# Residual rows added by TensorE before the closing norm of the second cross attention

### What is the reference?

```python
x = tgt + _mha(tgt, tgt, tgt, ..., tgt_mask)
x = _layernorm(x, g1, be1)
x = x + _mha(x, memory, memory, ...)      # ends with out @ ow + ob
x = _layernorm(x, g2, be2)                # the norm that the change touches
x = x + (jax.nn.relu(x @ w1 + b1) @ w2 + b2)
x = _layernorm(x, g3, be3)
```

### What does the change do?

In the second cross attention (`residual=True`) the fillers ahead of the last slice of Wo's product are replaced by one matmul per row tile, with the f32 identity as the stationary operand and `y` as the moving one, into `ps_y`. Where `close_and_feed` has a closing norm, the VectorE adds are left out, the statistics read `ps_y`, the centred rows are written back to `ps_y`, and the last step writes `y`. On ScalarE the root of row tile 0 now stands between W1's and W2's first split. Unused arguments (`side`, `fill`) are taken out of the norm.

```diff
--- before.py
+++ after.py
@@ -937,7 +937,7 @@
 
 
 def attention(nc, const, tag, k_parts, q_parts, values, queries, wo, bias, y, masked=False, ahead=None, probs=8, pairs=4, feed=None,
-              pair_above=False, heads=4, side=None, fill=(), quads=None, vectors=None, keys=None, after=None, ending=None, values_bias=None):
+              pair_above=False, heads=4, side=None, fill=(), quads=None, vectors=None, keys=None, after=None, ending=None, values_bias=None, residual=False):
 
 
 
@@ -1549,7 +1549,11 @@
 
             while len(wo_done) < KT * tiles:
                 k, r = divmod(len(wo_done), tiles)
-                if APART and (k, r) == (KT - 1, 0):
+                if residual and (k, r) == (KT - 1, 0):
+                    pe.wait_ge(biased, 1)
+                    for row in range(tiles):
+                        nc.tensor.matmul(ps_y[:, row, :], const["ident"][:], y[:, row, :], start=False, stop=False, skip_group_check=True)
+                elif APART and (k, r) == (KT - 1, 0):
                     keep_busy(nc, const, ps_t[:, 0, :], 4 * tiles - 1)
                 mm = wo_product(k, r)
             mm.then_inc(y_ready, 1)
@@ -1863,7 +1867,8 @@
 
     def row_stats(self, dve, y, r):
         nc = self.nc
-        dve.wait_ge(self.rows_ready, r + 1)
+        if self.rows_ready:
+            dve.wait_ge(self.rows_ready, r + 1)
         if r == 1:
             self.invert(dve, 0)
         nc.vector.bn_stats(self.stats[:, r, :], y[:, r, :]).then_inc(self.stats_done, 1)
@@ -1871,31 +1876,27 @@
         nc.vector.memset(self.pace[:, r], 0.0)
         nc.vector.bn_aggr(self.mv[:, r, :], self.stats[:, r, :]).then_inc(self.var_done, 1)
 
-    def vector(self, dve, y, side=None, fill=(0, 0)):
+    def vector(self, dve, rows, y):
         nc = self.nc
         dve.wait_ge(self.loaded, 32)
         dve.wait_ge(self.var_done, self.tiles)
         for r in range(self.tiles):
-            nc.vector.scalar_tensor_tensor(out=y[:, r, :], in0=y[:, r, :], scalar=self.mv[:, r, 0:1], in1=self.g_row,
+            nc.vector.scalar_tensor_tensor(out=rows[:, r, :], in0=rows[:, r, :], scalar=self.mv[:, r, 0:1], in1=self.g_row,
                                            op0=ALU.subtract, op1=ALU.mult).then_inc(self.centred, 1)
             if r == 1:
                 self.invert(dve, 1)
-                if side:
-                    side.vector(dve, fill[0])
             dve.wait_ge(self.rstd_done, r + 1)
             dve.wait_ge(self.centred, r + 1)
-            nc.vector.scalar_tensor_tensor(out=y[:, r, :], in0=y[:, r, :], scalar=self.rstd[:, r:r + 1], in1=self.s_row[:],
+            nc.vector.scalar_tensor_tensor(out=y[:, r, :], in0=rows[:, r, :], scalar=self.rstd[:, r:r + 1], in1=self.s_row[:],
                                            op0=ALU.mult, op1=ALU.add).then_inc(self.done, 1)
-        if side:
-            side.vector(dve, fill[1])
 
     def scalar_start(self, act):
 
         act.wait_ge(self.eps_set, 1)
         self.nc.scalar.activation(self.warm[:], self.eps[:, 0:1], ACT.Sqrt)
 
-    def scalar(self, act):
-        for r in range(self.tiles):
+    def scalar(self, act, part=None):
+        for r in range(self.tiles) if part is None else [part]:
             act.wait_ge(self.eps_set, 1)
             act.wait_ge(self.var_done, r + 1)
             self.nc.scalar.activation(self.std[:, r:r + 1], self.mv[:, r, 1:2], ACT.Sqrt, bias=self.eps[:, 0:1]).then_inc(self.std_done, 1)
@@ -1905,10 +1906,11 @@
 
 
 
-    def __init__(self, nc, core, const, y, tiles, norm):
+    def __init__(self, nc, core, const, y, tiles, norm, added=False):
+        self.added = added
         self.nc, self.y, self.tiles, self.ps_y = nc, y, tiles, const["ps_y"]
         self.y_done = core.sem("close_y_done")
-        self.norm = RowNorm(nc, core, "close_norm", norm, self.y_done, tiles) if norm else None
+        self.norm = RowNorm(nc, core, "close_norm", norm, None if added else self.y_done, tiles) if norm else None
         self.done = self.norm.done if norm else self.y_done
 
     def scalar(self, act):
@@ -1916,15 +1918,17 @@
             self.norm.scalar_start(act)
             self.norm.scalar(act)
 
-    def vector(self, dve, side=None, fill=(0, 0)):
+    def vector(self, dve):
         if self.norm:
             self.norm.vector_start(dve)
+        rows = self.ps_y if self.added else self.y
         for r in range(self.tiles):
-            self.nc.vector.tensor_tensor(self.y[:, r, :], self.ps_y[:, r, :], self.y[:, r, :], ALU.add).then_inc(self.y_done, 1)
+            if not self.added:
+                self.nc.vector.tensor_tensor(self.y[:, r, :], self.ps_y[:, r, :], self.y[:, r, :], ALU.add).then_inc(self.y_done, 1)
             if self.norm:
-                self.norm.row_stats(dve, self.y, r)
+                self.norm.row_stats(dve, rows, r)
         if self.norm:
-            self.norm.vector(dve, self.y, side, fill)
+            self.norm.vector(dve, rows, self.y)
 
 
 def close_attention(nc, const, tag, y, tiles, norm, side=None, fill=(0, 0), keys=None):
@@ -2012,7 +2016,7 @@
         h_done = core.sem("h_done")
         h_used = core.sem("h_used")
         y_done = core.sem("y_done")
-        closing = Closing(nc, core, const, y, tiles, closing_norm)
+        closing = Closing(nc, core, const, y, tiles, closing_norm, added=bool(closing_norm))
         last_vectors = NormVectors(nc, stack, f"{tag}_norm", *norm, loaded=core.sem("norm_loaded")) if norm else None
         row_norm = RowNorm(nc, core, "norm", last_vectors, y_done, tiles) if norm else None
         block = stack.enter_context(nc.Block())
@@ -2104,14 +2108,21 @@
 
         @block.scalar
         def _(act):
-            def split(i):
-                for n, done, used in ((2 * i, w1_hi_done, h_ready), (2 * i + 1, w2_hi_done, h_used)):
+            def split(i, which=slice(None)):
+                for n, done, used in ((2 * i, w1_hi_done, h_ready), (2 * i + 1, w2_hi_done, h_used))[which]:
                     act.wait_ge(feed.loaded[n % STAGES], (n // STAGES + 1) * 16)
                     wait_from(act, used, (i - SLOTS + 1) * PER_PIECE)
                     nc.scalar.activation(split_parts(n)[0], feed.place(n), ACT.Copy).then_inc(done, 1)
 
-            split(0)
-            closing.scalar(act)
+            if closing_norm:
+                split(0, slice(0, 1))
+                closing.norm.scalar_start(act)
+                closing.norm.scalar(act, 0)
+                split(0, slice(1, 2))
+                closing.norm.scalar(act, 1)
+            else:
+                split(0)
+                closing.scalar(act)
             for k in range(KT):
                 act.wait_ge(x_turned, k + 1)
                 nc.scalar.activation(xT_hi[:, k, :], ps_x[:, k % 2, 0:W], ACT.Copy).then_inc(x_hi_done, 1)
@@ -2159,7 +2170,7 @@
                 if norm:
                     row_norm.row_stats(dve, y, r)
             if norm:
-                row_norm.vector(dve, y)
+                row_norm.vector(dve, y, y)
 
         @block.gpsimd
         def _(pool):
@@ -2341,7 +2352,7 @@
 
             with joined(f"2{tag}", t["w1"], t["w2"]), ExitStack() as shared:
                 vectors = NormVectors(nc, shared, f"ff1{tag}_close", t["g2"], t["be2"], rows[0][:, OWN_TILES, :])
-                attention(nc, const, f"attn2{tag}", k2, q2, values, OWN, t["ca_ow"], t["ca_ob"], own, probs=4, pairs=3, feed=const["feed"], vectors=vectors, keys=keys, after=ACT.Sqrt,
+                attention(nc, const, f"attn2{tag}", k2, q2, values, OWN, t["ca_ow"], t["ca_ob"], own, probs=4, pairs=3, residual=True, feed=const["feed"], vectors=vectors, keys=keys, after=ACT.Sqrt,
                           ending=ending, values_bias=const["values_bias"] if ending else None)
                 close_and_feed(nc, const, f"ff1{tag}", vectors, own, OWN_TILES, t["b1"], t["b2"],
                                ACT.Relu, (t["g3"], t["be3"]), out, out_stored)
```

### Where does the old version spend its time?

How to read it: one execution, slowest core, us unless ns; L and a number is a source line. 1 busy time by engine, 2 the same in 40 slices (tenths; PEclk the granted TensorE clock), 3 DMA queues, 4 the chain that set the end, 5 groups by cost and what they waited for, 6 DMA issues and landing times. The chain is left out here.

```text
span 801.1 us, 11912 instructions; the slowest of 8 cores (792.3 to 801.1 us)
## 1 busy us (share of the span) xinstructions
PE 750.4 (94%) x4592; PEld 508.4 (63%) x4592; DVE 449.6 (56%) x656; ACT 382.5 (48%) x718; POOL 409.9 (51%) x234
## 2 busy tenths in 40 slices
PE   6999999999999999998999999899899999998994
PEld 4788887754444444444899697566665666554883
DVE  2345532777887887755543222654487686315653
ACT  3522421126666666675654331454424656764651
POOL 3501010627988778762555292756243577883550
PEclk9999999999999999999999999999999999999998
DMA  7999799741244421301745066552798173002720
GB/s 185 249 268 230 184 209 253 161 94 38 59 92 94 95 55 40 106 2 45 232 134 179 16 188 162 127 155 50 166 234 178 42 165 106 2 1 67 211 79 29
DMA packets 55545, 99.75 MB, mean 125 GB/s; under 512 B 5430, under 2 KB 30902, under 8 KB 52406
## 3 DMA queue, kind: packets, MB, share of 16 engines
q1 hardware_dynamic: 55484, 98.95, 49.8%
HBM read 76.45 MB, written 22.28 MB: 123 GB/s over the span
## 5 line engine op out<-in xcount | busy, mean ns | idle before, releaser
L1185 POOL TENSOR_TENSOR attn_pair<-attn_prob 128x768 f32<-128x768 f32 (+1 forms) x95 | 193.4, 2044 | 101.7 <-ACT attn_prob L1575 83.7
L1575 ACT ACTIVATE attn_prob<-attn_ps_t 128x384 f32<-128x384 f32 (+1 forms) x384 | 181.2, 523 | 107.1 <-PE attn_ps_t L1400 103.7
L1663 DVE TENSOR_REDUCE attn_mx<-sums 128x1 f32<-128x1024 f32 x132 | 157.9, 1217 | 54.5 <-PE sums L1348 53.8
L1400 PEld LDWEIGHTS attn_ps_t<-attn_early_q_st,attn_early_k_st 99*128 99x128 f32 x512 | 79.6, 188 | 95.5 <-ACT attn_prob L1575 79.8
L1400 PE MATMUL attn_ps_t<-attn_early_q_st,attn_early_k_st 99*128 99x384 f32 (+1 forms) x512 | 135.8, 356 | 3.5 <-ACT attn_prob L1575 2.8
L1348 PE MATMUL sums<-attn_early_k_st,attn_early_q_st 96*128 96x512 f32 x264 | 83.2, 404 | 1.5 <-DVE attn_mx L1663 1.4
L2151 DVE TENSOR_TENSOR ff_h_lo<-ff_h,ff_h_hi 128x384 fp32r<-128x384 f32 (+1 forms) x32 | 36.9, 1154 | 52.4 <-ACT ff_h L2125 52.4
L874 DVE SCALAR_TENSOR_TENSOR ctx_t_lo<-ctx_ps_y,columns,ctx_t_hi 128x512 fp32r<-128x512 f32 (+1 forms) x36 | 26.2, 735 | 70.1 <-ACT ctx_t_hi L835 70.1
L298 POOL MEMSET attn_early_k_st<- 3x4096 f32 (+2 forms) x7 | 21.6, 3085 | 82.1 <-DVE ctx_t_lo L874 76.0
L2173 POOL TENSOR_TENSOR ff_w_lo<-feed_attn,ff_w_hi 128x1024 fp32r<-128x1024 f32 x16 | 41.7, 2606 | 42.3 <-ACT ff_w_hi L2111 39.1
L835 ACT ACTIVATE ctx_t_hi<-ctx_ps_y,columns 128x512 fp32r<-128x512 f32 (+1 forms) x36 | 24.0, 676 | 73.9 <-DMA k_lo<-ctx_t_lo 39.1
(11 more groups left out here) (287 smaller groups left out, 1505.5 us busy)
## 6 DMA issues: line engine op xcount, KB each, us to landing
attn_early_k_st<-k_hi SPq DMA_DIRECT2D x64, 256.0 KB, 7.5
k_hi<-ctx_t_hi SPq DMA_DIRECT2D x32, 256.0 KB, 8.2
k_lo<-ctx_t_lo SPq DMA_DIRECT2D x32, 256.0 KB, 9.6
attn_early_k_st<-k_lo SPq DMA_DIRECT2D x32, 256.0 KB, 7.6
feed_attn<-in_L_xattn_W SPq DMA_DIRECT2D x16, 512.0 KB, 6.9
feed_attn<-in_L_xattn_w SPq DMA_DIRECT2D x16, 512.0 KB, 4.5
piece_stage<-in_ctx SPq DMA_DIRECT2D x8, 512.0 KB, 5.0
ctx_x<-in_ctx SPq DMA_DIRECT2D x3, 1024.0 KB, 10.6
```

The source lines that it names most:

```text
L1185: ops.tensor_tensor(pair[:, pair_slot(n), :], prob[:, slot_of(u, 2 * p), :], prob[:, slot_of(u, 2 * p + 1), :], ALU.add).then_inc(done, 1)
L1400: mm = nc.tensor.matmul(to, k_slot(slot)[0:ROWS, g, k * P:(k + 1) * P], q_st[0:ROWS, slot, g * queries:(g + 1) * queries], start=True, sto ...
L1575: nc.scalar.activation(prob[:, slot_of(u, k), j * BANK:(j + 1) * BANK], ps_t[:, j, 0:BANK], ACT.Exp, scale=SCALE).then_inc(exp_done, 1)
L1663: nc.vector.reduce_max(mx[:, u % 2, n:n + 1], tile, AX.X).then_inc(s_done, 1)
```

### What were the times without the change?

| what | value |
|---|---|
| median of three runs | 803.25 us |
| the profiled execution's own time | 803.15 us |
| its span on the slowest core (core 2) | 801.1 us |
| spans of the eight cores | 792.3 to 801.1 us |
| TensorE busy over the span | 750.4 us (94%) |
| VectorE, ScalarE, GpSimd busy | 449.6, 382.5, 409.9 us |
| TensorE busy from 730.4 to 737.0 us | 4.37 us (fillers and one transpose) |
| VectorE busy from 730.4 to 737.0 us | 6.01 us |
| granted clock from 715 to 789.4 us | 1.00 |

### What was expected?

The prediction took the serial closing before the last feed-forward to set the end. Removed adds save 0.73 and some 0.3 us, 1.0 us together; all else costs nothing, giving 802.2 us, range 800.7 to 803.9 us.

### Did it help?

The kernel needs nearly the same time, 0.37% less.

The changed kernel took 801.45 us (median of 20 runs) beside 804.0 us for the kernel before (20 runs); the ratio is 0.9963, with a 95% interval of 0.9946 to 0.9979. So it is faster, by 1.7 to 4.3 us of 804 and well within 2%, and the predicted 802.2 us with its range of 800.7 to 803.9 us holds the measured median. In the ratio the gain is about three times the forecast one. Runs in which one die was slowed down are left out of every ratio and mean here, but not out of the medians, so a ratio is not quite the quotient of its two medians.

A forecast was written before the change was run, and what follows sets the result against it.

The forecast's parts named there:

- W2's first split: ScalarE in the closing: it ends some 0.3 us later, long before its consumer, so that costs nothing.
- a serial chain: Closing ahead of the last feed-forward: TensorE has only filler there, so what is saved ends the kernel earlier.
- The sum of the adds: VectorE in the closing: removing the first add saves 0.73 us, the second some 0.3 us, 1.0 us in all.
- The place of the root: ScalarE in the closing: the gain holds only with row 0's root before W2's split; behind both, it waits to 732.47.
- PSUM reads: Closing norm on VectorE: reading PSUM instead of SBUF costs nothing, 0.1 us at worst.
- The identity products: TensorE before Wo's last product: two f32 products take 0.9 or 1.8 us and fit the 1.84 us filler gap.
- The way to a slower kernel: Identity products on TensorE: at four times the transposes' pace, 3.5 us, Wo's last product starts 1.7 us late; 804.0 us.
- the clock: TensorE: as it stays occupied, no change of clock was expected.

### Why was the prediction right in kind and too small by the first measurement?

**The main cause.** The two adds on VectorE lay on a serial chain that every engine waited for, between the last product of the cross attention and the first of the feed-forward. Without them the closing stage, from the norm's first memset on VectorE to the first product of the feed-forward, takes 8.89 us instead of 9.84 us on every core whose clock held. That is 0.95 us, and behind the stage nothing gave it back: the feed-forward from its first product to the final statistics took 49.5 us on most cores before and after.

**The sum of the adds held.** The prediction gave 0.73 us to the first add and 0.3 us to the second, 1.0 us together. The trace shows 0.73 and 0.23, together 0.96 us. The second add is worth less than its 0.66 us because the root of row 0's variance had hidden behind it; VectorE now stands idle for 0.42 us there.

**The place of the root is what lets the change pay.** The prediction said that the gain holds only because the root stands ahead of W2's split. With the adds moved and the root left behind both splits, VectorE waited 1.31 us for it, the stage was back at 9.78 or 9.79 us and the ratio to the kernel before was 1.0001 (0.9983 to 1.0019). With the root moved alone and the adds kept, the stage was 9.80 us and the ratio 1.0003 (0.9981 to 1.0024). Neither half is worth a tenth of a microsecond in the stage; both together are worth 0.95.

**W2's first split ended 0.33 us later in the block.** The prediction expected some 0.3 us, because row 0's root now stands ahead of it, and no cost. ScalarE finished it 2.33 us after its first split had begun, 2.00 before. It cost nothing: it was ready at 734.13 us, and GpSimd took it up at 737.58 us, when the norm was done.

**PSUM reads cost next to nothing, as priced.** The prediction put the norm's reads of PSUM in place of SBUF at nothing, 0.1 us at worst. The statistics took 0.70 us on PSUM and 0.69 us on SBUF, the centring 0.76 and 0.75 us, the last step 0.75 us on both. The Trainium skill, in "VectorE: DVE Perf Modes", section "The TRN2 errata", gives a fixed part of 120 cycles for an instruction that reads PSUM and 58 for one that reads SBUF; an estimate from that page would be 0.065 us more for the statistics and for the last step. The trace has 0.01 us at most, and the measurement decides.

**The identity products fitted the gap, with nothing to spare.** Forecast were 0.9 or 1.8 us; they took 1.84 us, and the gap before was 1.84 us. Each of the two took 0.92 us, four times the 0.23 us at which the fp32r products of the same 512 columns follow each other (727.28 to 727.50 and on), so it was the slow one of the two prices. The way to a slower kernel that the prediction named, 3.5 us for both, rested on the transposes' pace of 0.11 us for 128 columns; true f32 products run at twice that time per column, not at four times. The Trainium skill says in "FP8 and Floating Point Precision", section "TensorE Precision Notes", that a true f32 product makes four passes through the array; the trace agrees, 0.92 against 0.23 us.

**The step that missed is the clock.** The prediction expected no change of clock, because TensorE stays occupied. The granted clock on hand was that of the slowest core alone, 1.00 from 715 to 789.4 us. It says nothing of the other cores: in the kernel before, three of eight fell to half clock (1.2 GHz) in this very stage, and took 10.93 to 10.95 us for it. Nor is TensorE occupied throughout: it was idle for 1.06 us ahead of row 0's transpose and for 1.20 us behind it. The change shortens the first of these to about 0.1 us. Over all profiles, which are of several kernels, 15 of 32 cores fell with about 1 us of quiet ahead of row 0's transpose; with only the quiet of 1.2 us between the two rows' transposes, 4 of 16; with both filled, none of 16. That the quiet time brings the falls is shown by the last count, against 19 of 48 with quiet time left. That the change makes them fewer is not shown: the changed kernel had 1 fallen core of 8 in one profile and 3 of 8 in another, and the kernel before 3 of 8. If the pooled counts are taken as they are, 15/32 less 4/16 is 0.22 falls per core, at 1.1 us each 0.24 us; this is an estimate. Fewer falls do not explain the larger gain of the first measurement either: the kernel before with all its quiet time filled had no falls there and a ratio of 1.0001 (0.9984 to 1.0018). Had these falls been worth 0.5 us or so of the whole time, the interval could still hide it; it leaves no more than 1.3 us for all of them together.

**The size.** The first measurement says 3.0 us (1.7 to 4.3), against 0.95 us that the traces show on the chain and 1.0 us forecast. That the first measured median, 801.45 us, lies in the predicted range all the same is owed to the width of the range. Measured again beside the kernel before on one chip, the same kernel gave a ratio of 0.9981 (0.9964 to 0.9997) and a mean core span 1.24 +- 0.21 us shorter; with the last quiet time filled as well, 0.9977 (0.9961 to 0.9993) and 1.34 +- 0.32 us. The two measurements overlap. The best account is 0.95 us from the chain, which is shown, perhaps 0.2 us from fewer falls, and the rest of the first figure scatter of a time that is the slowest of eight cores, whose spans in one run differ by 8.5 us. The last two parts are argued, not shown: the first comparison was not resolved by core for the kernel before.

### What carries over to other kernels?

Before taking an instruction off a serial chain, look at what has been hiding behind it: here a root of 0.28 us on another engine took 0.42 us of waiting out of the 0.66 us of the add, and it took nearly the whole gain, 0.89 of 0.95 us, when W2's split of some 1 us still stood in front of it. A gap that is already filled with dummy matmuls is a place for real work at no cost, as long as the work fits (1.84 us of products in 1.84 us of gap). For a change of 0.1% in a time that is the slowest of eight cores, compare the length of the stage core by core, then the mean span of all cores, and the median of the kernel last.

### What did the runs show of the hardware that was not expected?

- Idle times of TensorE of about 1 us, 0.33 us of work, and 1.2 us, behind 3 to 4 us of dense fillers, were enough for the granted clock to fall to 0.50 on some cores and not on others of the same run (3 of 8 before, 6 of 8 with the root moved alone). The second of them alone was enough on 4 of 16 cores. A fall costs 1.09 to 1.11 us of stage in the kernel before, and 0.87 to 1.11 us in the other kernels. With the idle times filled, 0 of 16 cores fell. The Trainium skill, in "TensorE: Matmul & The Clock Gate", section "What's actually happening", says that the throttled state is the default and that activity releases it; the trace agrees in that filling the idle times kept the clock at 1.00 on all cores.
- Preventing these falls did not shorten the kernel before by an amount that its runs could show (mean span 0.12 +- 0.24 us shorter, where 15 of 32 cores at 1.09 us would make 0.5 us). The profiles show that a fall does reach the end of its core: the three fallen cores of the kernel before needed 70.9 to 71.1 us from the closing norm's first memset to their last instruction, the other five 69.7 to 70.5. And with the quiet time filled the clock does not fall in the feed-forward instead: it is granted at 1.00 on all eight cores for 47 us behind the first hidden product, as in the kernel before.
- An f32 matmul of 512 columns appears as two records and takes 0.92 us, while f32 transposes of 128 columns follow each other at 0.11 us (two in 739.09 to 739.30 us, core 2 of the kernel before): per column the transpose takes half the time of the product.
